# A tile of ones on 128 rows in place of 64, in a two-layer attention and FFN kernel

**Profiler page.** How to read it: one execution, slowest core, us unless ns; L and a number is a source line. 1 busy time by engine, 2 the same in 40 slices (tenths; PEclk the granted TensorE clock), 3 DMA queues, 4 the chain that set the end, 5 groups by cost and what they waited for, 6 DMA issues and landing times.

```text
span 169.2 us, 2285 instructions; the slowest of 8 cores (167.7 to 169.2 us)
## 1 busy us (share of the span) xinstructions
PE 156.0 (92%) x849; PEld 118.5 (70%) x849; DVE 87.9 (52%) x196; ACT 66.8 (39%) x139; POOL 62.9 (37%) x69
## 2 busy tenths in 40 slices
PE   6999999999999999796989999886899899999992
PEld 5767676787676775685767855455668778998781
DVE  0000110137582851577896688999885563840531
ACT  3014110072656583991169224376265232211110
POOL 4000030046349996503107943568100019911200
PEclk9999999999999999999999999997899999999999
DMA  4999999304054385320000543325400002000011
GB/s 115 264 262 318 344 332 316 129 0 124 0 128 126 126 234 158 100 86 2 0 4 0 155 170 108 90 71 175 148 0 0 4 2 62 0 0 0 0 66 62
DMA packets 6267, 18.10 MB, mean 107 GB/s; under 512 B 496, under 2 KB 752, under 8 KB 6128
## 3 DMA queue, kind: packets, MB, share of 16 engines
q1 hardware_dynamic: 5968, 15.69, 29.3%
q10 hardware_dynamic: 288, 2.27, 4.8%
HBM read 17.43 MB, written 0.52 MB: 106 GB/s over the span
## 4 chain that ended last, share of the span: by engine, by line
PE 63%; DVE 12%; POOL 8%; issue 7%; ACT 4%; DMA 3%; DVEq 0%; POOLq 0%; ACTq 0%
PE psum L863 11%; PE psum L166 8%; PE psum L168 8%; PE psum L167 8%; POOL w_low L357 6%; DMA stage<-in_down 3%; PE psum L955 3%; PE psum L946 2%; PE psum L931 2%; PE psum L927 2%; PE psum L873 2%; PE psum L981 2%; ACT arena L397 2%; DVE inverse_sums L682 1%; PE psum L967 1%
## 5 line engine op out<-in xcount | busy, mean ns | idle before, releaser
L357 POOL TENSOR_TENSOR w_low<-stage,w_high 128x512 fp32r<-128x512 f32 (+2 forms) x42 | 49.4, 1205 | 30.1 <-ACT w_high L397 30.0
L397 ACT ACTIVATE w_high<-stage 128x512 fp32r<-128x512 f32 (+2 forms) x42 | 23.2, 592 | 7.5 <-DMA stage<-in_g 2.8
L166 PE MATMUL psum<-w_high,h_split 128*128 128x448 f32 (+2 forms) x56 | 21.6, 386 | 0.0
L863 PE MATMUL psum<-ones 64*128 64x512 f32 x41 | 19.7, 650 | 1.3 <-POOL ones L341 1.3
L168 PE MATMUL psum<-w_high,h_split 128*128 128x448 f32 (+2 forms) x56 | 20.3, 363 | 0.0
L167 PE MATMUL psum<-w_low,h_split 128*128 128x448 f32 (+2 forms) x56 | 20.3, 362 | 0.0
L397 ACT ACTIVATE arena<-psum 128x512 f32<-128x512 f32 (+3 forms) x22 | 11.2, 516 | 20.8 <-PE psum L916 6.3
L863 PEld LDWEIGHTS psum<-ones 64*128 64x128 f32 x41 | 12.5, 323 | 4.3 <-POOL ones L341 1.3
L391 POOL TENSOR_TENSOR arena<-arena,choice 128x448 f32<-128x448 f32 x4 | 3.7, 934 | 29.6 <-DVE choice L824 20.0
L166 PE MATMUL psum<-w_high,inner_split 128*128 128x512 f32 x30 | 11.9, 396 | 0.0
L166 PEld LDWEIGHTS psum<-w_high,h_split 128*128 128x128 f32 x56 | 10.6, 189 | 1.8 <-issue 0.7
(11 more groups left out here) (207 smaller groups left out, 296.5 us busy)
## 6 DMA issues: line engine op xcount, KB each, us to landing
bit_stage<-in_bits SPq DMA_DIRECT2D x1, 2560.0 KB, 26.3
stage<-in_up SPq DMA_DIRECT2D x4, 512.0 KB, 17.1
stage<-in_down SPq DMA_DIRECT2D x4, 512.0 KB, 3.6
stage<-in_g SPq DMA_DIRECT2D x4, 448.0 KB, 3.6
stage<-in_u SPq DMA_DIRECT2D x4, 448.0 KB, 4.1
tables<-in_pack ACTq DMA_DIRECT2D x1, 1718.0 KB, 15.3
stage<-in_d SPq DMA_DIRECT2D x3, 512.0 KB, 4.8
tables<-in_pack SPq DMA_DIRECT2D x1, 566.0 KB, 25.6
```

The lines of the kernel that those rows point to most:

```text
L166: pe.matmul(out, lhs[0], rhs[0], start=start, stop=False)
L357: g.tensor_tensor(low, src, f32(high), ALU.subtract).then_inc(w_low, 1)
L397: copy = lambda dst, src, **k: a.activation(dst, src, ACT.Copy, **k)
L863: mm(psum[:, 7, :], ones[:, 0:P], ones[:, :], start=True, stop=True)
```

**Old kernel.**

- measured, median of 3: 171.78 us (171.63 to 172.82)
- profiled execution: 171.04 us
- its span, slowest core: 169.2 us (cores: 167.7 to 169.2)
- mean granted TensorE clock of the cores: 0.986 to 1.000
- TensorE busy: 156.0 us (92%)
- VectorE, ScalarE, GpSimd busy: 87.9, 66.8, 62.9 us
- the `keep` products: 41, busy 19.7 us

**Reference program.**

```python
x = x + L0_attn(L0_cond(x, cond))      # cond: out = einsum(W(cond), x) + bias(cond)[:, :, None]
x = x + L0_ffn(L0_conv(x, cond))       # conv over the 512 columns, then FFN, routed part, layernorm
x = x + L1_attn(L1_cond(x, cond))      # layernorm, ternary weights, 8-bit activations, rope
x = x + L1_ffn(L1_cond2(x, cond))      # 16 experts, top 2, silu

def cond(x, emb, W0, b0, W1, b1, W2, b2, weight, bias_k):
    h = gelu(gelu(emb @ W0 + b0) @ W1 + b1)
    att = softmax(h @ W2 + b2)
    agg_w = einsum('bk,koi->boi', att, weight[..., 0])
    agg_b = att @ bias_k
    return einsum('boi,bih->boh', agg_w, x) + agg_b[:, :, None]
```

**Patch.** The tile `ones` gets 128 rows instead of 64 (512 float32r columns in both cases). The products in `keep` and `spin` name the whole tile, so their weights go from 64x128 to 128x128 and what they stream from 64x512 to 128x512. The three places that add a bias have only 64 rows of it and now name 64 rows of the ones; the code of `keep` and `spin` is not edited. The number of products stays as it is.

```diff
-    ones32, ones = sb("ones32", [P, P]), sb("ones", [2 * C, D], F32R)
+    ones32, ones = sb("ones32", [P, P]), sb("ones", [P, D], F32R)
...
-                mm(dst.rearrange("p (q n) -> p q n", q=Q), ones[:, 0:P],
+                mm(dst.rearrange("p (q n) -> p q n", q=Q), ones[0:2 * C, 0:P],
                    rows[:, c, tile].unsqueeze(1).broadcast_to([2 * C, Q, P]), start=True, stop=False)
...
-                mm(bank(name, i), rows[:, 1, tile], ones[:, :], start=True, stop=False)
+                mm(bank(name, i), rows[:, 1, tile], ones[0:2 * C, :], start=True, stop=False)
```

**After the run.** Change in run time: -7.2%.

The changed kernel takes 159.97 us (158.55 to 161.03, 4 runs) against 172.30 us (171.63 to 174.28) of the kernel before in the same comparison: a ratio of 0.928, 95% interval 0.920 to 0.935. The prediction said 161.0 us, 157.8 to 165.5.

The account below looks back on a forecast made before the run. It took TensorE at 1.2 GHz to bound the first 30 us, and the transfers of x and the expert matrix after the change. Sum: 171.8 - 11.2 + 0.4 = 161.0 us; range 157.8 to 165.5.

Parts of the forecast that it names:

- the prediction's first and main step: First 30 us: products on 128 rows raise TensorE from 1.2 to 2.4 GHz within the first 18.
- The transfers as the new bound: Before the first mix0: x lands near 16.9 us, expert matrix near 18.8; mix0 near 20.7 instead of 31.95, 11.2 earlier.
- The shift lasts to the end: From the first mix0 on: the 11.2 us shift lasts, as later weights are loaded when stage buffers come free.
- The last term, 0.4 us lost net: Spins near 100 to 120 us may give back 0.5 us, hidden waits lose as much; the sum adds 0.4.
- The other side that was named: First 28 us: not rows; nothing moves early, fuller spins lower the later clock, 173.8 us; chance of over 1% slower 0.03.

**Why the prediction was right, and where its terms were off.**

**The main cause.** The kernel's 41 early products of ones, whose result nobody reads, stand on the chain of waits, and on 64 rows they left TensorE at the lower of its two levels, 1.2 GHz, for about 30 us in which it was never idle. On 128 rows it reaches 2.4 GHz within the first 18 of them (on the slowest core between about 6 and 7 us: 6 of them fall in the microsecond from 6.3 us, 3 or 4 in each of the four before). With these 41 products alone put back on 64 rows, the time goes from 160.0 us back to 170.9, and the first mix0 (the first layer's bias and mixing product) from 20.3 us to 32.2, as before the change. That rows would raise the clock early was the prediction's first and main step, and it is shown.

**That rows are what counts, and not being busy.** With 128 rows for only the first 18 products, the granted clock fell to 0.50 at 12 to 14 us, depending on the core, with TensorE busy without a gap, and the kernel took 166.7 us. 128 rows by 64 columns of weights, as many cells as 64 by 128, gave 158.8 us, and 128 rows of which half held zeros gave 160.0 us. The Trainium skill, in "TensorE: Matmul & The Clock Gate", section "What's actually happening", says that the clock has two states, 1.2 and 2.4 GHz, and that how busy TensorE has been recently decides between them. The trace agrees as to the two levels, and differs as to "busy": TensorE was busy for 5.00 of 5.00 us in stretches in which the clock fell or stayed low. The measurement decides: here products of ones on 64 rows, however dense, neither raised the clock nor held it.

**The transfers as the new bound.** The prediction let x, landing at 16.9 us, set the start of "kernels" (the products that make the mixing kernels), and the expert matrix, landing at 18.8 us, that of the latent product, which was to take 1.7 us, with mix0 at 20.7. mix0 came at 20.3 us in the mean, 20.40 on the slowest core. The sum fits, the reason only in part. On the slowest core the two transfers were issued at 1.17 and 2.15 us, and took (KB, median us from issue to landing):

```profile
x<-in_x SPq DMA_DIRECT2D x1, 512.0 KB, 14.0
arena<-in_expert SPq DMA_DIRECT2D x1, 256.0 KB, 16.1
```

So x landed at 15.2 us and the expert matrix at 18.3 us, and TensorE went on without a gap: its own products set the starts, "kernels" at 16.65 us and the latent product, which took 1.92 us, at 18.48. On three of the eight cores the chain does go back to the transfer of x or of the expert matrix. That the two bounds lie so close at the latent product (0.2 us here, up to about 1 us on other cores) is partly luck for the forecast; it also means that a still faster chain could have gained no more than that before mix0.

**The shift lasts to the end.** True: mix0 11.91 us earlier in the mean of the cores, the spans 11.96 us shorter. The weights that come later are loaded when stage buffers come free, and these moved too: the chain reaches one such wait at 49.30 us, before at 60.85.

**The last term, 0.4 us lost net.** The two effects named for it, 0.5 us gained by fuller spins (the products of ones later on) and as much lost to waits that had been hidden, cancel and do not give 0.4. Neither was found: the spans shrank by as much as mix0 moved, and with the spins alone on 64 rows the kernel took 159.3 us, as with 128. The fall of the granted clock near 100 to 120 us is still there on some cores, now at 102 to 110 us. Windows of core 4 of the changed kernel (TensorE busy us and instructions, granted clock, DMA share, GB/s):

```profile
102.00:106.00 4.00, 2.46 (x24) 0.92 0.55 195
106.00:110.00 4.00, 4.00 (x20) 0.65 0.55 183
```

What brings it about was not tried. So the forecast of 161.0 us was 1.0 us too high: the measured ratio makes 12.5 us of gain out of 172.3, and the forecast was 10.8.

**The other side that was named** (the clock is held down by something else in the first 28 us, such as the transfers that end then, for 173.8 us) fell: with 128 rows the clock rose between about 6 and 7 us, in the middle of the transfers, which moved 368 GB/s in the microsecond from 6.3 us.

**What the prediction did not see.** It gave all of the gain to the clock and did not ask what the kernel does without its early products of ones. The kernel before without them takes 161.6 us: 10.4 of the 12.3 us of the medians can be had by doing nothing in their place. Along the two chains the products of ones themselves gave 6.56 us and the real products 5.02 us. The products of ones on 128 rows are worth about another 2 us over none at all (1.7 by the medians; ratio 0.928 for 0.941).

**What to carry to other kernels.**

Give a product that only keeps TensorE's clock up all 128 rows: 64 did not do, and nothing between was tried; 64 or 128 columns of weights, and zeros in half of the rows, made no difference here. Time a filler as work on the chain: where it did not raise the clock it took about twice as long as at the high level (2.43 us for 1.26), so always compare with the kernel without it. To see the level at a kernel's start, compare the spacing of one kind of product early and late, and do not rely on the granted-clock row before its first change.

**What the runs showed that I had not expected.**

- TensorE, busy without a gap from 1.3 us on, was still at the lower level at 25 us (five products of 512 columns on 64 rows in 2.43 us, against 1.26 us on 128 rows), and a TensorE already at the higher level fell back at 12 to 14 us once its products of ones filled 64 rows.
- The granted clock reads 1.00 in the kernel before while products run at the lower level; in the kernel with only the first 18 products of ones on 128 rows it reads 0.50, after a fall, for the same pace.
- Zeros in half of the rows changed nothing (ratio 0.928 in both cases).
- With no early filler at all, no core's granted clock fell later on in the profiled execution, and that of one to three cores did in the other rounds. In the mean of the cores mix0 comes 2.7 us later than with the 128-row products of ones, and the end only 1.9 us. Whether that is chance or the timing of the second layer was not tried.
